# Moving the second batch's first projections into the attention's tables, the FFN's first bias to ScalarE, some loads later, and context chunks into pairs

### What is the reference?

```python
def block(src, mask, timestep, attention_bias, ...):          # layers L0 and L3
    emb = silu(_sin_emb(timestep)) @ W_ada + b_ada
    scale, shift = jnp.split(emb[:, None, :], 2, axis=-1)
    x = _ln(src) * (1.0 + scale) + shift
    q, k, v = (heads(x @ W + b) for W, b in ((Wq, bq), (Wk, bk), (Wv, bv)))
    scores = jnp.einsum('bhqd,bhkd->bhqk', q / math.sqrt(8), k) + attention_bias
    probs = jax.nn.softmax(jnp.where(mask, -jnp.inf, scores), axis=-1)
    ctx = jnp.einsum('bhqk,bhkd->bhqd', probs, v)
    x = x + (ctx.transpose(0, 2, 1, 3).reshape(B, S, D) @ Wo + bo)
    ff = _gelu2((_ln(x) * g2 + beta2) @ W1 + b1) @ W2 + b2     # gelu2(z) = z * sigmoid(1.702 z)
    return x + ff
x = block(x, ...); x = expert_ffn(x, expert_idx); x = rotate(x, theta, phi); x = block(x, ...)
```

### What does the change do?

The first norm and projections of batch 1, `centre(1)` included, become dots inside the tables, the first of which now stands in row 2. The order tables of all engines are new; in the one of TensorE a run of `C` has two or four chunks, and `s` and `T` mostly alternate. Of the runs of `C`, 57 stood in the old table (52 of one chunk, 4 of two, 1 of four), and 19 stand in the new one (6 of two, 13 of four). The FFN's first bias was a bfloat16 matmul of its split parts into the bank ahead of the W1 matmul; it is now added by a ScalarE activation from PSUM to SBUF, and the tanh and the product after it read that tile. `x[1]`, the second W_ada, the experts and the second layer's weights are loaded later, and the wait for the key rows stands at the first score tile, behind the branch on `by_query`.

The table of TensorE, and then the rest of the diff; the tables of the other engines and declarations are left out:

```diff
 PE_ORDER = (
-    "......sssssssTTTTsss..ssTTTTsssTTTTs",
-    "ssssTTTTsssTTTTsssCsCsTTTsTssCTTTTs",
-    "ssCsssFsTTTsCTTTTTsssCsCTTTTsssCssTTTT",
-    "sssTTTTsssFCssCTTTTsTsTTTsssCsCsTTTTs",
-    "ssFssTTTTsssCTTTTsssCsCTTTTsssCssTTTT",
-    "sssTTTTsssFCssC.TTT.TTT.TTs.ssCssCs.sTTTT........s",
-    "ssF....TTTsTssCssCs....TTT.TTTss.TTsssC.ssCTT.TTs.",
-    "sssFT.TssTTsCs...TTTsssCCTCssFsTTTTsssTTTTTTTTCC",
-    "sssCsCsssFTTTsss.Ts.TTT.Tsss.sTTT.Ts",
-    "sss........TTT....TsssCCssCssC....TTT.TTTss.TTsssTT.TsT",
-    "ssF.sTT.TTsssC.sTTTTs...TTTsssCTCCsssFsTTTsT",
-    "ssssTTTTsssCTTTTsssCsCTTTTsssCssTTTT",
-    "sssTTTTsssFCssCTTTTsTsTTTsssCsCsTTTTs",
-    "ssFssTT.TTs.TTT.sssCsC.TsTTTTsss.CssCTT........TTs",
-    "ssFssTTTTsssCTTTTsssCsCTTTTsssCssTTTT",
-    "sssTTTTsssFCsTTTTsssCsCTTTTsssCssTTTTFTTTTCCCCF.............",
+    "sssssssTsTsTsTsTsTsTsTsTsT",
+    "sTssTsTsTsTsTCCCC.Fss.sTTsTsT..sssTTT...s",
+    "ssTTTTTssssTsTTTTCCCC..ssFsTsTsTsTTssTTs",
+    "sssTTTssTsTsTTTsCCCCsssTFsTsTsTTTsTsT",
+    "ssssTsTTssTTTsTssTsCCCCsssTFsTsT",
+    "sTs.TTsT.sssTT.sTsT.ssTTTs.sTsCC....s.ss",
+    "sT.sCC..Fsss....ssTTTTTsTsTsTsTTTTTTTTTCCCCsssTT....Fss",
+    "s.sTT.sTsTsTsT.sTsTTsT.ssTTs.CCs.ssTsTTCC...FTTTTTTTTTTTTTTCCCCF.",
+    "sss.sss.s.ssTTsTsT.TsTsTTs....s.s",
+    "ssT.T..sssT....ssTsTTTTsTCCCCsss....Fsss.sTT.",
+    "ssTTTs.sTssTTTT.ssTs.sTTTs.CCsss...ss",
+    "sTTTCCsTsTFTTsTsTTsTsTTsTsTssTTCCCCsssTFsTsT",
+    "sTsTTTsTsTsTssTTsTsTsTsTCCCCsssTFsTsT",
+    "sT.sTTss.ssTsT.TsTs.sTTTs.sTsTsTCCCC.....F.ss.",
+    "ssT.sTsTTsTsTsTTsTsTsTsTTTTTTCCCCsssTFsTs",
+    "sTTsTTTssTsTsTsTssTsTsTTsTCCCCsssTFsTTTTTTTTTTTTTTCCCCF.............",
 )
...
 BEFORE = [("scalars", 0), ("centre", norm("ada", 0)), ("variance", norm("ada", 0)), ("cond", 0),
-          ("spread", norm("ada", 0)), ("q", 0), ("k", 0), ("keys", 0), ("centre", norm("ada", 1)), ("v", 0)]
-DENSE = [("variance", norm("ada", 1)), ("spread", norm("ada", 1)), ("cond", 1), ("q", 1), ("k", 1), ("v", 1),
+          ("spread", norm("ada", 0)), ("q", 0), ("k", 0), ("keys", 0), ("v", 0)]
+DENSE = [("centre", norm("ada", 1)), ("variance", norm("ada", 1)), ("spread", norm("ada", 1)), ("cond", 1), ("q", 1), ("k", 1), ("v", 1),
          ("rot", 0), ("rot", 1)]
 for _k in range(BLOCKS):
     _u = norm("ffn", _k)
...
             "rot": lambda n: (rot_ready, n + 1),
             "back": lambda n: (ctx_back_copied, n + 1),
             "proj": lambda n: (proj_added, n + 1),
-            "hid": lambda n: (act_ready, n + 1),
+            "hid": lambda n: (hid_based, n + 1),
             "ffn": lambda n: (ffn_added, n + 1),
             "pre": lambda n: (pre_ready, n + 1),
             "expert": lambda n: (expert_added, n + 1),
...
             qkv_weights(0)
             load_mask(sp, range(QT // 2, QT))
             sp.dma_start(vec_d[:, :, :], a["vec"].rearrange("(h d) l v -> d h (l v)", d=HD)).then_inc(vec_in, 16)
-            sp.dma_start(x[:, 1, :], a["x_t"][1]).then_inc(x_in[1], 16)
             qkv_weights(1)
-            sp.dma_start(w_ada[:, 1, :], a[f"{LAYERS[1]}_cond_W_ada"]).then_inc(ada_in[1], 16)
             for head in range(BIAS_HEADS - 3):
                 first_bias(head)
-            for l, n in enumerate(LAYERS):
-                sp.dma_start(hid_row[l:l + 1, :], a[f"{n}_cond_b1"]).then_inc(hid_row_in, 16)
             sp.wait_ge(fill_done, 3)
             sp.dma_start(q_stack[KP:KR, :, :], ones_bf[0:1, :].unsqueeze(1).to_broadcast([1, B * H, S])).then_inc(key_rows_in, 16)
             sp.wait_ge(idx_in, 16)
...
             for n in range(3):
                 first_bias(BIAS_HEADS - 3 + n)
                 load_stacks(1 + n)
+                if n == 0:
+                    sp.dma_start(x[:, 1, :], a["x_t"][1]).then_inc(x_in[1], 16)
+                    sp.dma_start(w_ada[:, 1, :], a[f"{LAYERS[1]}_cond_W_ada"]).then_inc(ada_in[1], 16)
             store_parts(1)
             sp.wait_ge(parts_out, 16 * 2 * PARTS * 2)
             load_block(1)
 
+            def dense_weights(l):
+                n = LAYERS[l]
+                sp.dma_start(wo[:, l, :], a[f"{n}_cond_Wo"]).then_inc(attn_w_in[l], 16)
+                sp.dma_start(w1[:, l, :], a[f"{n}_cond_W1"]).then_inc(ffn_w_in[l], 16)
+                sp.dma_start(w2[:, l, :, :], a[f"{n}_cond_W2"].rearrange("(c p) n -> p c n", p=P)).then_inc(ffn_w_in[l], 16)
+
+            dense_weights(0)
             for l, n in enumerate(LAYERS):
-                sp.dma_start(wo[:, l, :], a[f"{n}_cond_Wo"]).then_inc(attn_w_in, 16)
-                sp.dma_start(w1[:, l, :], a[f"{n}_cond_W1"]).then_inc(ffn_w_in, 16)
-                sp.dma_start(w2[:, l, :, :], a[f"{n}_cond_W2"].rearrange("(c p) n -> p c n", p=P)).then_inc(ffn_w_in, 16)
-            sp.wait_ge(hid_step, 5)
-            sp.wait_ge(fill_done, 5)
-            for l in range(2):
-                sp.dma_start(hid_bias[0:PARTS, l, :], hid_split[l:l + 1, :, :]).then_inc(hid_bias_in, 16)
+                for c in range(FC):
+                    sp.dma_start(b1[:, l, c:c + 1], a[f"{n}_cond_b1"][0:1, c * P:(c + 1) * P].rearrange("a p -> p a")).then_inc(b1_in, 16)
+
+            sp.wait_ge(scores_ready, IB * TILES)
             for b, e in enumerate(experts):
                 sp.dma_start(wi_e[:, b, :], a["L1_cond_Wi"][bass.ds(e, 1)].rearrange("a p n -> p (a n)")).then_inc(expert_in, 16)
                 sp.dma_start(wo_e[:, b, :, :], a["L1_cond_Wo"][bass.ds(e, 1)].rearrange("a (c p) n -> p (a c) n", p=P)).then_inc(expert_in, 16)
...
                 for c, w in enumerate(("bo", "gamma", "beta")):
                     sp.dma_start(vec_e[:, b, c:c + 1], a[f"L1_cond_{w}"][bass.ds(e, 1)].rearrange("a p -> p a")).then_inc(expert_in, 16)
 
+            dense_weights(1)
+
             for k in range(B, BLOCKS):
                 store_parts(k)
                 sp.wait_ge(parts_out, 16 * 2 * PARTS * (k + 1))
...
             nc.gpsimd.memset(ones[:, :], 1.0).then_inc(fill_done, 1)
             nc.gpsimd.memset(ones_bf[:, :], 1.0).then_inc(fill_done, 1)
             nc.gpsimd.memset(v[:, :, :, :, HD:VC], 1.0).then_inc(fill_done, 1)
-
-            nc.gpsimd.memset(hid_bias[:, :, :], 0.0).then_inc(fill_done, 1)
             for l in range(2):
 
                 pool.wait_ge(qkv_in[l], 16 * 4)
...
                 if l == 0:
                     rsqrt(0)
 
-            def split_hidden_biases():
-                pool.wait_ge(hid_row_in, 16 * 2)
-                nc.gpsimd.tensor_copy(hid_split[:, 0, :], hid_row[:, :]).then_inc(hid_step, 1)
-                pool.wait_ge(hid_step, 1)
-                nc.gpsimd.tensor_tensor(hid_row[:, :], hid_row[:, :], hid_split[:, 0, :], ALU.subtract).then_inc(hid_step, 1)
-                pool.wait_ge(hid_step, 2)
-                nc.gpsimd.tensor_copy(hid_split[:, 1, :], hid_row[:, :]).then_inc(hid_step, 1)
-                pool.wait_ge(hid_step, 3)
-                nc.gpsimd.tensor_tensor(hid_row[:, :], hid_row[:, :], hid_split[:, 1, :], ALU.subtract).then_inc(hid_step, 1)
-                pool.wait_ge(hid_step, 4)
-                nc.gpsimd.tensor_copy(hid_split[:, 2, :], hid_row[:, :]).then_inc(hid_step, 1)
-
             def dense():
                 yield
                 rsqrt(1)
-                yield
-                split_hidden_biases()
                 yield
                 for u in range(2, len(NORMS)):
                     rsqrt(u)
...
                         act.wait_ge(hid_ready, n + 1)
                         if c == 0:
                             act.wait_ge(parts_out, 16 * 2 * PARTS * min(k + 2, BLOCKS))
+                            act.wait_ge(b1_in, 16 * 2 * FC)
+                        nc.scalar.activation(hidden[:, c, :], bank_of(("hid", n)), ACT.Identity, scale=1.0,
+                                             bias=b1[:, k // B, c:c + 1]).then_inc(hid_based, 1)
+                        yield
+                        act.wait_ge(hid_based, n + 1)
                         if c > 1:
                             act.wait_ge(act_ready, n - 1)
-                        nc.scalar.activation(gate[:, c % 2, :], bank_of(("hid", n)), ACT.Tanh, scale=0.851).then_inc(gate_ready, 1)
+                        nc.scalar.activation(gate[:, c % 2, :], hidden[:, c, :], ACT.Tanh, scale=0.851).then_inc(gate_ready, 1)
                         yield
                     if k < B:
                         for half in range(2):
...
                 act.wait_ge(ctx_ready, QT * (step + 1))
                 if step > 0:
                     act.wait_ge(ctx_turned, step)
-                else:
-                    act.wait_ge(hid_step, 5)
                 nc.scalar.activation(ctx_raw[:, :], ctx_acc[:, :], ACT.Copy).then_inc(ctx_copied, 1)
 
             meanwhile, shifts, exps, copies = dense(), 0, 0, 0
...
                 bank = open_bank(("hid", n))
                 if c == 0:
                     pe.wait_ge(ln_out, norm("ffn", k) + 1)
-                    pe.wait_ge(fill_done, 5)
-                    pe.wait_ge(hid_bias_in, 16 * 2)
```

(72 more changed lines are left out.)

### Where does the old version spend its time?

The page is one execution under the profiler, slowest core; times in us unless marked ns, Lnnn a source line. Parts: engine busy times, 40 slices in busy tenths (PEclk is TensorE's granted clock), DMA queues, the critical chain, the costliest instruction groups (busy, mean ns, idle before and its releaser), DMA issues.

```text
span 400.7 us, 6706 instructions
## 1 busy us (share of the span) xinstructions
PE 355.0 (89%) x2202; PEld 209.4 (52%) x2202; DVE 288.4 (72%) x1022; ACT 229.6 (57%) x396; POOL 150.0 (37%) x156
## 2 busy tenths in 40 slices
PE   4725689999999999999889999998999999999566
PEld 2314266565656655566546446665566545556132
DVE  2551799879798687599757774999888687895132
ACT  3410265867768653956737457767677664768201
POOL 2205245545454342264434322625546333452010
PEclk9985689999999999999999999999999999999959
DMA  5889999999999840366999631788999654700000
GB/s 164 324 268 240 222 292 303 288 303 336 381 379 308 303 186 1 119 226 235 317 270 244 247 105 62 267 311 280 276 300 334 255 204 164 279 7 0 0 0 28
DMA packets 27571, 88.39 MB, mean 221 GB/s; under 512 B 5064, under 2 KB 15886, under 8 KB 19344
## 3 DMA queue, kind: packets, MB, share of 16 engines
q10 hardware_dynamic: 8936, 61.08, 44.2%
q1 hardware_dynamic: 18600, 26.86, 23.1%
HBM read 81.04 MB, written 6.82 MB: 219 GB/s over the span
## 4 chain that ended last, share of the span: by engine, by line
PE 73%; issue 12%; DVE 6%; DMA 4%; ACT 2%; POOL 1%; SPq 0%; POOLq 0%; ACTq 0%; DVEq 0%
PE ring L843 25%; PE ctx_acc L854 13%; PE score L833 13%; PE ring L745 4%; PE ring L796 3%; PE ring L715 2%; PE ring L701 2%; PE ring L695 2%; DMA k_stack<-scratch_k 2%; PE ring L807 2%; PE ring L753 2%; PE ring L708 1%; PE ring L744 1%; DMA scratch_k<-work 1%; PE ring L862 1%
## 5 line engine op out<-in xcount | busy, mean ns | idle before, releaser
L539 POOL TENSOR_TENSOR bias<-row_max,bias 128x512 f32<-128x512 f32 x128 | 132.3, 1049 | 173.9 <-DVE row_max L1153 173.3
L1153 DVE CUSTOM_DVE_ANT_0 bias<-score,bias 128x512 f32<-128x512 f32 x256 | 166.4, 685 | 20.2 <-issue 18.6
L631 ACT ACTIVATE probs<-ring 128x512 f32<-128x512 f32 x256 | 135.2, 602 | 56.9 <-PE ring L843 54.3
L843 PEld LDWEIGHTS ring<-const,bias 128*128 128x128 f32 x1024 | 114.7, 143 | 35.7 <-issue 25.7
L843 PE MATMUL ring<-const,bias 128*128 128x128 f32 x1024 | 129.2, 276 | 4.2 <-ACT bias L623 3.7
L833 PE MATMUL score<-k_stack,q_stack 73*128 73x512 bf16 x256 | 79.1, 388 | 7.9 <-DVE row_max L1153 7.0
L854 PE MATMUL ctx_acc<-probs,v 128*9 128x512 f32 x512 | 65.6, 594 | 0.0
L623 ACT ACTIVATE bias<-bias,row_max 128x512 f32<-128x512 f32 x64 | 46.0, 721 | 28.0 <-DVE row_max L1153 27.9
L833 PEld LDWEIGHTS score<-k_stack,q_stack 73*128 73x128 bf16 x256 | 28.0, 115 | 51.4 <-DVE row_max L1153 42.9
L1160 DVE TENSOR_SCALAR bias<-bias,row_max 128x512 f32<-128x512 f32 x64 | 46.1, 720 | 0.9
L496 POOL TENSOR_TENSOR rstd<-rstd,minus_half 128x4 f32<-128x4 f32 x10 | 10.3, 1028 | 48.6 <-DVE rstd L961 48.5
(11 more groups left out here) (106 smaller groups left out, 243.3 us busy)
## 6 DMA issues: line engine op xcount, KB each, us to landing
bias<-in_bias_dram ACTq DMA_DIRECT2D x58, 1024.0 KB, 7.7
bias<-in_bias_dram SPq DMA_DIRECT2D x6, 1024.0 KB, 10.1
scratch_q<-work SPq DMA_DIRECT2D x12, 384.0 KB, 3.9
q_stack<-scratch_q SPq DMA_DIRECT2D x16, 288.0 KB
k_stack<-scratch_k SPq DMA_DIRECT2D x48, 96.0 KB
scratch_k<-work SPq DMA_DIRECT2D x12, 128.0 KB, 4.1
w<-in_L_cond_W_dram SPq DMA_DIRECT2D x4, 256.0 KB, 31.5
x<-in_x_t_dram SPq DMA_DIRECT2D x2, 256.0 KB, 2.9
```

What stands on the lines that cost most here:

```text
L539: nc.gpsimd.tensor_tensor(tile, top.to_broadcast([P, S]), tile, ALU.subtract).then_inc(shift_pool, 1)
L631: nc.scalar.activation(probs_of(step, j, c), bank_of(("turn", n)), ACT.Exp, scale=-1.0).then_inc(probs_ready, 1)
L843: mm = nc.tensor.transpose(bank[:, t * P:(t + 1) * P], bias[:, head % BIAS_HEADS, t, c * P:(c + 1) * P], ident)
L1153: nc.vector.tensor_tensor_reduce(bias[:, slot, t, :], score[:, m % BANKS, :], bias[:, slot, t, :], 1.0, LOWEST, ALU.add, ALU.max, row_max[ ...
```

### How fast was the old version?

| what | us |
|---|---|
| time, median of 3 runs (lowest, highest) | 406.48 (405.68, 406.50) |
| profiled execution, its own time | 402.47 |
| its span | 400.7 |
| TensorE busy | 355.0 (89%) |
| VectorE busy | 288.4 (72%) |
| ScalarE busy | 229.6 (57%) |
| GpSimd busy | 150.0 (37%) |
| chain of waits: share of PE, of issue, of DVE | 73%, 12%, 6% |

### What happened to the run time?

Run time went up by 1.6%.

The changed kernel takes 412.85 us (median of 4 runs, 410.22 to 413.18); the kernel before takes 406.08 us (403.62 to 406.50). The ratio is 1.0165, with a 95% interval of 1.0106 to 1.0224: the change makes it slower by 6.8 us. The profiled executions differ by somewhat more, 410.9 us of span against 400.7 us.

What follows compares the result with a forecast made beforehand. TensorE was taken to set the pace, with 73% of the chain of waits, unless VectorE became the limit. Gains of 6, 5 and 4 us, together 15 of 406.5, less 1 us for waits, gave 392 us, range 382 to 402.

Steps and rivals of the forecast that it cites:

- Less 1 us for tighter waits between engines: Across the kernel: tighter waits between engines would take 1 us off the 15 us of gains.
- The bias off TensorE, 5 us: FFN: 16 bias matmuls leave TensorE, 0.43 us each in the last FFN, less inside the attention; some 5 us gained.
- Longer runs of context chunks, about 6 us: Attention on TensorE: 19 runs for 57, each run less worth 0.1 to 0.2 us; about 6 us gained.
- The start, 4 us: Kernel start: projections inside the tables let the first score start near 32 us, not 43.55; 4 of 11 us counted.
- The slower ending: Attention: TensorE waits 0.3 us a head over 64 heads, late projections delay second batch's stacks; 410 us, slower's chance 0.10.

### Why was the prediction wrong?

The prediction was 392 us, 14 us less than before; the kernel took 412.85 us, 6.8 us more than the 406.08 us of the kernel before beside it. It added up three gains of 6, 5 and 4 us and took off 1 us.

**"Less 1 us for tighter waits between engines": the step that failed.** It looked at the waits within the attention, head by head, and not at the one dependence that goes out to DRAM. The main cause of the loss is that at the openings of the second layer, for batch 0 and for batch 1, the score tiles wait for the stacks of queries and keys, which are stored to DRAM in parts and read back. TensorE waited 14.2 us for them, against 0.9 us before, and heads 28 to 48 took 125.0 us against 112.1 us. With the stacks loaded ahead of time, from other data, the changed kernel took 397.0 us and the old one 401.9 us, 15.9 and 4.2 us less than with the wait in place: the change is then a gain of 4.9 us, and it is this wait that turns it into a loss.

A gain of 4.9 us is still far from the 14 us that were predicted, so the gains were too large as well.

**The bias off TensorE, 5 us: wrong.** The prediction counted each removed matmul at nearly its full length because TensorE sets the pace in the attention. With the tables of before, and no stack waited for, the kernel took 402.5 us with the bias on ScalarE and 401.9 us with it on TensorE. The FFN is a chain through three engines inside TensorE's fixed order: in the first FFN the W1 stretch got 0.6 us shorter, and the W2 matmuls behind it took 1.0 us longer, as the way to each leads over one more activation. With the new tables the bias was not tested alone.

**Longer runs of context chunks, about 6 us: the work fell, but the time isn't shown to.** Most of the new runs have four chunks, not the two of the title. As a group the context matmuls keep TensorE busy for 58.5 us and not 65.6 us, with 19 runs for 57. A group's figure says little, though: one context matmul is as long as before (593 and 594 ns), and the groups of turns and of score tiles, which now alternate, grew by 12.6 and 13.4 us. From the first row maximum of head 8 to that of head 16 both tables hold almost nothing but attention. The windows of the kernel before, then of the changed one (busy times of TensorE, its weight loads, VectorE, ScalarE and GpSimd, then PEclk and DMA):

```profile
77.74:110.19 32.45, 32.35 (x244) 19.58 (x236) 27.53 (x110) 23.43 (x43) 16.34 (x16) 1.00 1.02 336
```

```profile
71.08:103.83 32.75, 30.34 (x227) 19.39 (x225) 28.99 (x122) 24.03 (x43) 16.82 (x16) 1.00 0.94 291
```

TensorE has 2.0 us less to do there, and the stretch takes 0.3 us longer: TensorE now waits 1.8 us for row maxima, where it waited for none. No run changed the runs of chunks alone.

**The start, 4 us: about right, but not isolated.** The first row maximum comes 9.2 us earlier, and 7.1 us of that are left at head 28, with the gain of all longer runs up to there in it. It varies: the four traces with the new tables reach head 28 at 169.6 to 179.4 us, the four with the old ones at 179.1 to 180.7 us (the last section says what differs).

The first of the two waits comes from the DMA engines. The new table ends the first layer with 14 transposes in a row, so that ScalarE finishes four heads within 7 us (their bias loads go out at 192.3, 195.5, 197.3 and 199.0 us), just while the parts of batch 0 are being stored (190.7 to 194.8 us). With those four loads held back until the stacks were in, the last store took 2.6 us instead of 13.9 us, heads 28 to 32 took 9.3 us less, and the kernel 407.05 us. That the loads hold up the store is thus shown. How they do it is read from the packets alone: the size of the delay fits taking turns, packet against packet. In the trace of the changed kernel, from 200.1 us (where the four stores ahead of the last two had landed) to 208.7 us, 332 store packets of 1 KB and 340 bias packets of 8 KB passed, 46 and 309 ns each in the mean: as many of the one as of the other, but an eighth of the bytes, 0.34 MB against 2.79 MB. With the bias loads held, 611 store packets started in the 2.6 us behind the last store's issue. The Trainium skill says in "DMA: Bandwidth & Descriptors", section "Queues, rings and completion order", that each DMA engine goes round between the queues that have work for it, one packet at a time; by that rule a queue of small packets beside one of large packets gets the small share, and the trace agrees with its 332 and 340 packets, if the profile's packets are those of the page, which no run here shows.

That the projections of batch 0 reach their stores late in the first place is read from the traces alone, and wasn't tested. The output of its attention comes back through TensorE 8.7 us earlier than before (123.1 us against 131.8 us), but its stores begin 3.8 us later. Between the expert layer's two groups of matmuls TensorE's new table places a long piece of the other batch's attention. TensorE's timeline of the changed kernel (L742 and L798 are the expert's, L836 turns, L847 context chunks):

```profile
147.75 3.60 PE L742 MATMUL ring<-x,wi_e 128*128 128x512 f32 x8
...
156.00 4.09 PE L836 MATMUL ring<-const,bias 128*128 128x128 f32 x36
160.02 3.62 PE L847 MATMUL ctx_acc<-probs,v 128*9 128x512 f32 x32
...
165.12 3.60 PE L798 MATMUL ring<-work,wo_e 128*128 128x512 f32 x8
```

It is 13.8 us from the end of the first to the start of the second (151.35 to 165.12 us), where it was 5.1 us. Also, no score tile stands behind the new projections that doesn't need their result: the old table had 9 of the 128 score tiles of the first layer left at that point, the new one has none.

The second wait (5.3 us) was not removed: holding two bias loads there shortened it to 0.8 us, but the bias of the first head behind it then came late, ScalarE stood still for 3.95 us in that wait too, and the kernel took 407.6 to 415.6 us.

**The end** takes 4.4 us more, which the prediction had not counted either. In the new table 14 turns stand behind the last score tile and not 8, and from the last row maximum to the end of the last context chunk it is 10.1 us and not 7.8 us. This was read from the traces and not tested; in the two kernels whose stacks were loaded ahead the end differs by less than 2 us (54.0 and 52.2 us).

The slower ending that the prediction named came out near in its number, 410 us, but not in its cause. It had waits for maxima and bias loads in every head, and late stacks of the second batch. TensorE waited 8.9 us for row maxima from 40 us on, where it had waited 7.0 us, and heads 0 to 28 lost only 2.0 us. So that the number was near is luck.

### What carries over to other kernels?

A fixed order that makes one stretch denser can use up the work that stood behind a long dependence; that it did so here is read from the tables and traces, not tested. Before moving such a table, measure the longest way from a result to its next use (here projection, parts, store, load, score tile), and count what the order leaves to do in the meantime. A prefetch that is issued when a buffer comes free goes out in bursts when its consumer is made to run in bursts; if a store that the next stage waits for shares the DMA engines with it, the prefetch should go behind it, unless the next stage needs the prefetch as well. A matmul taken off the busiest engine counts only if the engine that takes over isn't in the chain of the matmul behind it.

### What did the runs show that I had not expected?

- The last of six stores, of 128 KB, took 2.6 us with the DMA engines free of bias loads and 13.9 us beside four of 1 MB.
- The old table can lose the same race. With its tables and only the bias moved to ScalarE, an execution of 412.83 us had TensorE waiting 6.9 us for the stack of keys; in the trace of the kernel before it was 0.9 us. That may be part of the scatter of single executions; it was not tested.
- The stall costs a little more than its length: without it heads 28 to 32 took 9.3 us less, for a wait of 8.9 us. The granted clock was 0.71 in 205 to 214 us and 0.59 in 214 to 220 us, with TensorE busy for 0.34 us of the first stretch, so the work behind the stall began at the low level of 1.2 GHz: the matmul pair of the output projection there is 1.91 us long, and 1.10 us in the run without the stall. The Trainium skill, "TensorE: Matmul & The Clock Gate", Part 1, calls the low clock the default that activity releases; for this stall the trace agrees.
- The clock also differed between runs where no engine stalled for long. In the run with four loads held it was at its low level between 60 and 70 us, where the changed kernel had full clock; head 4 to head 8 took 27.7 us and not 21.4 us. The run with the stacks loaded ahead had the same 27.7 us in its profiled execution, of 401.34 us; its other four took 394.86 to 397.20 us. With four loads held, TensorE had been busy for 5.00 of 5 us and then 4.33 of 5 us ahead of the fall. The windows of the held run (busy times, PEclk, DMA):

```profile
50.00:55.00 5.00, 5.00 (x47) 2.31 (x45) 0.89 (x3) 2.77 (x5) 0.61 (x1) 1.00 1.02 309
55.00:60.00 5.00, 4.33 (x29) 2.44 (x21) 3.26 (x12) 1.20 (x2) 2.04 (x2) 0.97 0.87 270
60.00:65.00 5.00, 4.06 (x18) 3.51 (x18) 4.16 (x18) 2.72 (x5) 3.02 (x3) 0.50 0.65 250
```

TensorE was nearly always busy until the clock fell, so what made the difference there stays open.
